# Two experts' outputs produced in token order, and the first half's query products ahead of the last expert unit

## The diff under test

The second product of experts 0 and 1 is taken with tokens on the partitions: four matmuls of a 128-token tile against the weight in place of one over 512 tokens. The gate is then a value per partition, read from `gate_`, and VectorE adds gate times output onto the residual tiles x2 in one operation per tile, eight tiles per expert. The two transfers of 512 KB of late gate rows, their multiplications and sums go. The transposes of the residual x2 into the experts' bank move from expert 3's units to expert 7's. The bank of a half is then the finished sum, and ScalarE copies it to yT (an alias of xT's storage), one copy of 512 columns for the first half and two of 256 for the second. The query products of the first half are put before the last unit's second product; the maximum over the queries of a half is a step of its own, ahead of the statistics of the second half. Two groups of weight transposes come three units later.

```diff
@@ sync
-                if k == RING - 1:
-                    for late in range(LATE):
-                        sp.dma_start(late_rows[late], gates[late:late + 1, :].broadcast_to([128, TOKENS]))\
-                            .then_inc(late_in[late], 16)
@@ scalar
+            def experts_columns(h, k):
+                evac(yT[:, k], bank[2 + h][:, k.start - h * HT:k.stop - h * HT], y_done,
+                     UNITS - 2 * FC * (HALVES - 1 - h), yT_ready)
...
             for p in range(GATED, UNITS):
                 if split(UNIT[p][0]):
                     high(p)
+                if p + 2 == UNITS - 1:
+                    experts_columns(0, slice(0, HT))
                 if GATED + NB <= p + 2 < UNITS:
                     gelu(p + 2)
-                if p in (20, 22):
-                    weight_columns((p - 20) // 2)
+                if p in (23, 25):
+                    weight_columns((p - 23) // 2)
+            for k in range(TPB):
+                experts_columns(1, slice(HT + k * TPB * D, HT + (k + 1) * TPB * D))
             act.wait_ge(pb_in, 16)
             act.wait_ge(tg_ready, 1)
             act.activation(wp_t[:, :], B("wpT"), ACT.Copy, scale=tg[:, G_XATTN1:G_XATTN1 + 1]).then_inc(wp_ready, 1)
@@ vector
-            def late_gate(k, h): ...
-            def late_sum(h): ...
-            def experts_sum(h): ...
+            def late_add(e, h):
+                dve.wait_ge(gate_ready, h + 1)
+                dve.wait_ge(xn_act, by_act(4))
+                if e == 0:
                     dve.wait_ge(y0_ready, h + 1)
+                    dve.wait_ge(late_gated, h + 1)
                 else:
                     dve.wait_ge(y_done, GATED)
+                for t in range(TILES):
+                    n = h * TILES + t
+                    src = y0[:, n * D:(n + 1) * D] if e == 0 else bank[h][:, t * D:(t + 1) * D]
+                    last = dve.scalar_tensor_tensor(out=x2[:, n, :], in0=src, scalar=gate_[:, n, e:e + 1],
+                                                    in1=x2[:, n, :], op0=ALU.mult, op1=ALU.add)
+                last.then_inc(late_gated, 1)
...
-                elif p in (13, 14):
-                    late_gate(1, p - 13)
-                elif p in (LAST, LAST + 1):
-                    late_gate(0, p - LAST)
-                elif p in (LAST + 2, LAST + 3):
-                    late_sum(p - LAST - 2)
-                elif p == UNITS - 4:
-                    experts_sum(0)
+                elif p in (17, 18):
+                    late_add(1, p - 17)
+                elif p in (24, 25):
+                    late_add(0, p - 24)
...
             experts_statistics(0)
-            experts_sum(1)
             q_values(0)
+            q_max(0)
             experts_statistics(1)
             q_less_max(0)
             q_values(1)
+            q_max(1)
             q_less_max(1)
@@ tensor
-                mm(bank[h][:, :], raw(e)[:, k], ge[p % NB][:, :], start=c == 0, stop=c == FC - 1).then_inc(y_done, 1)
+                for t in range(TILES):
+                    last = mm(bank[h][:, t * D:(t + 1) * D], ge[p % NB][:, t * D:(t + 1) * D], raw(e)[:, k],
+                              start=c == 0 and t == 0, stop=c == FC - 1 and t == TILES - 1)
+                last.then_inc(y_done, 1)
...
             def experts_to_tokens(h):
-                pe.wait_ge(yT_ready, h + 1)
                 for t in range(TILES):
+                    pe.wait_ge(yT_ready, 1 + (1 + t // TPB) * h)
...
             for p in range(GATED, UNITS):
                 if p == UNITS - 3:
                     experts_to_tokens(0)
+                if p == UNITS - 1:
+                    query_products(0)
+                if UNIT[p][0] == EXPERTS - 1:
+                    experts_residual(UNIT[p][1], range(2 * UNIT[p][2], 2 * UNIT[p][2] + 2))
                 y_unit(p)
                 if p + NB < UNITS:
                     z_unit(p + NB)
-                if p in (17, 19):
-                    weight_columns((p - 17) // 2)
+                if p in (20, 22):
+                    weight_columns((p - 20) // 2)
...
             pe.wait_ge(const_late, 1)
-            pe.wait_ge(wT_ready, 2)
-            query_products(0)
             experts_to_tokens(1)
```

More of the change, by code:

```diff
@@ L183, in build @@
         x4T = sb("x4T", [128, TOKENS])
-        late_rows = [t[:, :, :].rearrange("p t d -> p (t d)") for t in (xn, x4)]
-        y1 = x4T
         wb_max = sb("wb_max", [128, 3 * IC * NBLK])
@@ L268, in build @@
         gates_out = [sem(f"gates_out{h}") for h in range(HALVES)]
-        late_in = [sem(f"late_in{e}") for e in range(2)]
-        pv_read, y0_ready, late_gated = map(sem, ("pv_read", "y0_ready", "late_gated"))
+        pv_read, y0_ready, late_gated, qmax_ready = map(sem, ("pv_read", "y0_ready", "late_gated", "qmax_ready"))
         wq0_ready, s_biased, s_bias_mm, s_bias_ready = map(
@@ L1029, in low @@
                                   ALU.subtract).then_inc(lo_done, 1)
-            def late_gate(k, h):
-                dve.wait_ge(late_in[k], 16)
-                if k == 0:
+            def late_add(e, h):
+                dve.wait_ge(gate_ready, h + 1)
+                dve.wait_ge(xn_act, by_act(4))
+                if e == 0:
                     dve.wait_ge(y0_ready, h + 1)
-                    dve.tensor_tensor(half(y0, h), half(y0, h), half(late_rows[0], h), ALU.mult).then_inc(late_gated, 1)
+                    dve.wait_ge(late_gated, h + 1)
                 else:
                     dve.wait_ge(y_done, GATED)
[L1038 to L1049, removed]
+                for t in range(TILES):
[4 more added lines that the diff above has]
+                last.then_inc(late_gated, 1)
             def projection_weights():
@@ L1103, in q_values, with q_max @@
                 n.then_inc(q_read, 1)
+            def q_max(h):
+                dve.wait_ge(q_read, h + 1)
+                dve.tensor_reduce(qmax[h][:, :], by_head(qe[h]), X, ALU.max).then_inc(qmax_ready, 1)
             def q_less_max(h):
-                dve.wait_ge(q_read, h + 1)
-                link(dve.tensor_reduce(qmax[h][:, :], by_head(qe[h]), X, ALU.max))
+                dve.wait_ge(qmax_ready, h + 1)
                 dve.tensor_tensor(by_head(qe[h]), by_head(qe[h]), qmax[h][:, :].unsqueeze(2).broadcast_to(wide),
@@ L1481, in y_first @@
                     pe.wait_ge(y0_ready, h + 1)
-                mm(bank[h][:, :], raw(e)[:, k], ge[p % NB][:, :], start=c == 0, stop=c == FC - 1).then_inc(y_done, 1)
+                for t in range(TILES):
+                    last = mm(bank[h][:, t * D:(t + 1) * D], ge[p % NB][:, t * D:(t + 1) * D], raw(e)[:, k],
+                              start=c == 0 and t == 0, stop=c == FC - 1 and t == TILES - 1)
+                last.then_inc(y_done, 1)
             def experts_residual(h, which):
+                pe.wait_ge(late_gated, LATE * HALVES if h else LATE * HALVES - 1)
                 for t in which:
@@ L1497, in y_unit @@
                     last = three(bank[2 + h][:, :], w_hi[e][:, k], w_lo[e][:, k], h_hi[p % NB][:, :],
-                                 h_lo[p % NB][:, :], start, stop, (lo_done, split_count(p)),
-                                 (lambda: experts_residual(h, range(2 * c, 2 * c + 2))) if e == LATE + 1 else None)
+                                 h_lo[p % NB][:, :], start, stop, (lo_done, split_count(p)))
                 else:
@@ L1517, in experts_to_tokens, with query_products @@
                 last.then_inc(yN_mm, 1)
+            def query_products(h):
+                pe.wait_ge(wqc_ready, 1)
+                pe.wait_ge(wT_ready, 2)
+                pe.wait_ge(yT_ready, 1 + HALVES * h)
+                for t in range(TILES):
+                    last = mm(bank[h][:, t * D:(t + 1) * D], half(yT, h)[:, t * D:(t + 1) * D], wqc[:, :],
+                              start=True, stop=True)
+                last.then_inc(q_mm, 1)
             def gate_columns(h):
@@ L1557, in _ @@
                     z_unit(p + NB)
-                if p in (17, 19):
-                    weight_columns((p - 17) // 2)
+                if p in (20, 22):
+                    weight_columns((p - 20) // 2)
             def key_products(k):
                 pe.wait_ge(k1_soft, 3)
-                pe.wait_ge(yT_ready, k + 1)
+                pe.wait_ge(yT_ready, 1 + HALVES * k)
                 rows_ = slice(k * CTX, (k + 1) * CTX)
```

## The computation

```
# second block: gate is zero but for two experts of each token
for e in range(8):
    h = gelu(tokens @ w1[e].T)
    y = h @ w2[e].T
    out = out + gate[:, e:e + 1] * y
x = x + tanh(g_ffn[0]) * out
# third block, q, of layernormed tokens, 16 heads of 8 channels
q = softmax(heads(layernorm(x) @ Wq.T + bq))
```

## Where the time went without the edit

| what | value |
|---|---|
| time, median of 3 runs | 134.69 us |
| time of the profiled execution | 134.73 us |
| its span in the profile | 132.9 us |
| TensorE busy | 113.7 us, 86% |
| VectorE busy | 113.7 us, 86% |
| ScalarE busy | 82.0 us, 62% |
| GpSimd busy | 33.1 us, 25% |
| mean granted TensorE clock | 0.957 of full speed |
| the chain that ended last, by engine | PE 58%, DVE 20%, issue 9%, ACT 5%, POOL 4% |

### Its profile

How to read it: one execution, slowest core, us unless ns; L and a number is a source line. 1 busy time by engine, 2 the same in 40 slices (tenths; PEclk the granted TensorE clock), 3 DMA queues, 4 the chain that set the end, 5 groups by cost and what they waited for, 6 DMA issues and landing times.

```text
span 132.9 us, 1955 instructions
## 1 busy us (share of the span) xinstructions
PE 113.7 (86%) x582; PEld 81.7 (61%) x582; DVE 113.7 (86%) x330; ACT 82.0 (62%) x161; POOL 33.1 (25%) x58
## 2 busy tenths in 40 slices
PE   6999989999999999999999999875999930069990
PEld 4777867457656787887665777764888500046670
DVE  5788989799998999969969698889698999798972
ACT  3345385827765867698337053476768999990830
POOL 2005801240348900033000295635011040101000
PEclk9999999999999999999999999999999997557998
DMA  4898000000229933232000000000000000000004
GB/s 127 249 406 360 32 0 0 0 0 5 79 94 305 351 107 94 90 79 79 0 5 0 0 0 2 0 0 5 2 0 0 0 2 0 0 0 0 0 5 158
DMA packets 4413, 8.76 MB, mean 66 GB/s; under 512 B 417, under 2 KB 1825, under 8 KB 4146
## 3 DMA queue, kind: packets, MB, share of 16 engines
q1 hardware_dynamic: 4400, 8.63, 19.0%
q10 hardware_dynamic: 2, 0.00, 0.0%
HBM read 8.07 MB, written 0.56 MB: 65 GB/s over the span
## 4 chain that ended last, share of the span: by engine, by line
PE 58%; DVE 20%; issue 9%; ACT 5%; POOL 4%; DVEq 0%; POOLq 0%; ACTq 0%
PE bank L1502 8%; PE bank L1451 6%; PE bank L1453 6%; PE bank L1456 5%; PE bank L1482 4%; PE bank L1329 4%; DVE amax_u L1193 3%; PE bank L1355 3%; DVE amax_g L1193 3%; PE bank L1349 2%; PE bank L1350 2%; PE bank L1686 2%; DVE hidden L1238 2%; PE bank L1335 2%; DVE nx L1243 2%
## 5 line engine op out<-in xcount | busy, mean ns | idle before, releaser
L582 ACT ACTIVATE hidden<-bank 128x512 f32<-128x512 f32 x32 | 18.5, 595 | 15.7 <-PE bank L1456 15.6
L1329 PE MATMUL bank<-zero 128*128 128x256 f16 x112 | 17.8, 314 | 11.7 <-ACT ng L730 10.2
L1329 PEld LDWEIGHTS bank<-zero 128*128 128x128 f16 x112 | 12.2, 112 | 15.6 <-ACT ng L730 11.0
L1451 PE MATMUL bank<-xhi,we_hi 128*128 128x512 f32 x32 | 17.1, 533 | 0.0
L1453 PE MATMUL bank<-xhi,we_lo 128*128 128x512 f32 x32 | 12.6, 394 | 0.0
L428 POOL TENSOR_TENSOR rstd<-var,neg_half 128x4 f32<-128x4 f32 x7 | 7.1, 1014 | 20.6 <-DVE var L786 20.5
L1456 PE MATMUL bank<-xlo,we_hi 128*128 128x512 f32 x32 | 12.0, 396 | 0.0
L1502 PE MATMUL bank<-hidden,wexp 128*128 128x512 f32 x24 | 11.9, 592 | 0.0
L441 POOL TENSOR_TENSOR we_lo<-wexp,we_hi 128x256 fp32r<-128x256 f32 (+1 forms) x8 | 8.0, 1006 | 11.8 <-DVE gate L957 8.6
L1028 DVE TENSOR_TENSOR low_parts<-hidden,high_parts 128x512 fp32r<-128x512 f32 x12 | 9.5, 789 | 0.9 <-ACT high_parts L588 0.8
L1022 DVE TENSOR_TENSOR hidden<-hidden,q_exp 128x512 f32<-128x512 f32 x12 | 8.8, 745 | 0.8 <-DMA q_exp<-gates 0.5
(11 more groups left out here) (282 smaller groups left out, 293.1 us busy)
## 6 DMA issues: line engine op xcount, KB each, us to landing
wexp<-in_experts SPq DMA_DIRECT2D x2, 1024.0 KB, 9.2
q_exp<-gates SPq DMA_DIRECT2D x6, 256.0 KB, 3.2
q_soft<-gates SPq DMA_DIRECT2D x6, 256.0 KB, 3.4
wq<-in_lpbq SPq DMA_DIRECT2D x1, 576.0 KB, 11.2
stream<-in_x SPq DMA_DIRECT2D x2, 256.0 KB, 4.5
xn<-gates SPq DMA_DIRECT2D x1, 512.0 KB, 6.2
x<-gates SPq DMA_DIRECT2D x1, 512.0 KB, 7.0
pa<-in_packa SPq DMA_DIRECT2D x1, 325.5 KB, 3.1
```

Source lines behind the costliest of these rows:

```text
L582: act.activation(ge[p % NB][:, :], bank[4 + p % NB][:, :], ACT.Gelu).then_inc(gelu_done, 1)
L1329: mm(bank[b][:, 0:256], zero16[:, 0:128], zero16[:, 0:256], start=True, stop=True)
L1451: mm(out_, w_hi[e][:, k], half(xhi, h), start=True, stop=False)
```

## Forecast, written ahead of the run

The prediction took TensorE to bound the expert units and all to be serial from the second half's queries on. A loss of about 1.6 us there became 134.69 plus about 1.5, so 136.2 us, range 134.9 to 137.3.

## Timing with the edit

Slower: a run takes 1.7% more time than it did.

The changed kernel takes 137.19 us, median of 4 runs (136.97 to 137.45), against 134.74 us (134.51 to 135.24): a ratio of 1.0174, 95% interval 1.0142 to 1.0206. Run again unchanged in the last experiment it took 136.69 us, ratio 1.0139 (1.0103 to 1.0175).

A forecast was written before the change was run, and what follows sets the result against it.

The forecast's parts named there:

- later end of the last unit: End of the expert units on TensorE: moves from 74.03 to about 75.15 us, perhaps 0.2 less.
- the loss behind it: From the last unit's end to the second half's queries: ScalarE's late constants and table load add 0.6 us.
- the expert units are bound by TensorE, so VectorE's work there is worth nothing: Expert units: TensorE sets the time, so removing VectorE work and transfers there gains nothing by itself.
- on TensorE little changes: Expert units: four-tile second products cost eight units 0.24 us more; the residual's transposes only change place.
- Moved query products: End of the expert units: the first half's query products put 0.89 us in front of the last unit's end.
- Four-tile products: Second products on TensorE: 0.89 us as four tiles against 0.86 as one matmul, 0.24 us for eight units.
- A gain of 0.2 us from a weight split on GpSimd: Expert units: the split no longer disturbs a VectorE operation that TensorE waits for, perhaps 0.2 us gained.
- ScalarE's order: Behind the last unit: copies, then constants and Exp table load, 2.0 us more; kv_raw at 77.7 us, not 76.15.
- The maximum taken early saves nothing: VectorE behind the last unit: the first half's reciprocals stand behind the second half's queries, so the early maximum gains nothing.
- from there all is serial, about 1.6 us is lost: From the second half's queries on VectorE, everything follows in series, so about 1.6 us is lost.
- The 1.6 us at the second half's queries: VectorE: these queries wait for GpSimd's rstd and go from 78.92 to about 80.5 us.
- The strongest way to the other side: Table load and late adds cost nothing, early first-half queries and maximum outweigh the moved products: about 134.2 us.

## Review

### Why the prediction was right in its direction and short in size

**Main cause.** The expert units end later, and nothing behind them makes up for it. From the first expert product to the end of the last unit the kernel before takes 54.45 us; the changed kernel takes 56.32 us in one trace, and 57.41 in another, in which a 16 KB write took 3.0 us instead of 1.6 and TensorE waited 1.1 us for gate rows. Of the 1.87 us in the trace with the short write, 0.9 are the query products put ahead of the last unit: put back, they give 0.85 us of the expert units again (136.63 us in all, against 137.19 and 136.69 for the changed kernel), and moved ahead in the kernel before they alone make it 136.16 us against 134.67. Another 0.7 us are VectorE's additions of expert 1, which make TensorE wait for low parts (the remainders of split hidden values, which VectorE makes for a unit's last product): with one tile of four added the units took 56.70 us and not 57.41, both with the long write, and with the query products put back, spreading expert 1's additions one per unit took them from 55.47 to 54.74 us. The rest is 0.21 us for the four-tile products and 0.27 for gate rows that still come late, less 0.2 for a wait that the change removed. These add up to the 1.87 us, so nothing is left over for the moved transposes of the residual and of the weights. The shares are read from lengths in one trace of each kernel. The medians with one thing undone (136.77 us with ScalarE's constants ahead of its last copies, 136.63 with the query products put back, 136.57 with one tile of four added) lie too near the changed kernel's own 136.69 to show them. Clear of the noise are 135.54 against 136.69 us, with the query products put back, expert 1's additions spread out and ScalarE's constants first, and 136.16 against 134.67 us, for the move of the query products in the kernel before.

**The direction and the forecast time** (slower, 136.2 us with a range of 134.9 to 137.3; measured 137.19, and 136.69 again) held, the time at the edge of the range, but that is in part luck, since two errors in the sum worked against each other. The later end of the last unit was put at about 1.0 us and was 1.87 (2.96 with the long write); the loss behind it was put at 0.6 us and was 0.2.

**Step that failed first: "the expert units are bound by TensorE, so VectorE's work there is worth nothing", and "on TensorE little changes".** The first is true of work taken away and was wrongly used for work put in. VectorE had 0.2 us of slack per unit of 1.40 us, and 2.06 us of additions came into two neighbouring units. I read VectorE's total, which falls from 113.7 to 112.7 us, and not the place. The last unit's end was forecast at 75.0 to 75.15 us and came at 76.58, and at 75.91 in the trace with the short write.

**Moved query products: 0.89 us ahead of the last unit.** Right, by 0.92 us in the kernel before and 0.85 in the changed one. The median of the kernel before rose by 1.49 us with the move alone; 1.07 of it are in the lengths of its trace, and what the rest is stays open.

**Four-tile products: 0.24 us for eight units.** Right: the first second product behind these units starts 19.68 us after the first expert product, and 19.47 in the kernel before, so 0.21 us in all. These products were not run alone. With the query products put back, the additions spread out and ScalarE's order mended, the expert units still take 0.29 us more than before; beside the 0.21 us this has 0.27 for gate rows that come late, a wait that the forecast didn't have, and the gain of the next step.

**A gain of 0.2 us from a weight split on GpSimd that no longer meets a VectorE operation.** It came as forecast. In the kernel before, the split ran from 61.02 to 62.15 us, and VectorE's subtraction for the low parts, begun at 61.49, took 1.21 us and not 0.68. TensorE's product that waits for it stands in the chain as:

```profile
62.80 0.45 PE bank L1355
```

The other products of this kind take 0.23 us there, and in the changed kernel this one does too, so 0.2 us are gained. It was small beside the new wait.

**ScalarE's order: the projection constants and the table load behind the last copies.** The mechanism is in the trace: 2.57 us from the last unit's end to kv_raw, forecast 2.7. The term was oversized as a loss, though. Before, 2.12 us passed there as well, filled by TensorE's work, and with the constants and the table load put ahead of the copies, and nothing else, kv_raw came 0.73 us sooner while 0.39 of it went again to GpSimd and VectorE meeting each other, so that it is worth about 0.3 us. The table load took 1.28 us and the next activation came 0.01 us behind it. The Trainium skill's "ScalarE: Activation LUTs", section "What ACT_TABLE_LOAD costs", gives 1283 ns for the load, which agrees, and 1380 ns of drain on top, which this trace does not show.

**"The maximum taken early saves nothing; from there all is serial, about 1.6 us is lost."** Not all is serial. The stretch from the last unit to the reciprocals of the first half costs only 0.2 us more than before (8.13 against 7.94 us). From kv_raw to the reciprocals it is even 0.26 us shorter: the second half's queries start 2.89 us after kv_raw and not 2.77, but the reciprocal follows 2.67 us after them and not 3.05. Before, VectorE waited 0.25 us there for TensorE's sums of the first half, and in the changed kernel these are there in time. The maximum taken early is not the reason: with the query products moved in the kernel before, and the maximum in its old place, the reciprocal came 2.67 us behind the queries too. The 1.6 us at the second half's queries were a true reading of a position, but 1.0 of them were the later end of the last unit, and the other 0.6 shrank to 0.2. The strongest way to the other side, 134.2 us, did not come about: with the query products behind the last unit, expert 1's additions one per unit and ScalarE's constants ahead of its copies, and nothing left out, the kernel took 135.54 us, ratio 1.0061 (1.0028 to 1.0093), so the kernel before was still faster.

**What stays open.** How often the long write occurs, and whether the change makes it likelier. From the write's issue to the next issue it was 3.03 and 1.57 us in the changed kernel, 3.27, 1.81, 3.26 and 2.05 us in four variants of it, and 1.47 us both in the kernel before and in its variant. With the rows made independent of that write (all taken from the first half's gates) the kernel took 137.20 us, no less, but in its one trace the first expert product began 0.55 us later than in the changed kernel's second trace, so this run does not settle it. That leaves up to 1.1 us of single executions, and an unknown part of it in the medians.

### What to carry to other kernels

In a stretch that TensorE bounds, ask of added VectorE work how much slack one unit has and how large one piece is: eight additions in two units cost 0.7 us, and one per unit over eight units did not hold TensorE up. Work moved ahead of the last instruction of a stretch delays all that hangs on it, and takes away the work that hid the hand-over to another engine: 0.89 us of products moved cost 1.1 us by the lengths in the trace. Judge by lengths between events that all traces share, since the starts of one program differ from execution to execution.

### What the runs showed of the hardware

One 16 KB write with a wait for its end took from 1.47 to 3.27 us in otherwise like executions. The first expert product started between 19.17 and 20.14 us, in kernels whose program up to there is the same. And one GpSimd power operation over 128x4 values took 1.00 us alone, but 1.38 and 1.52 us when it began while VectorE ran a subtraction with two operands in SBUF. In the kernel before the order was the other way: the subtraction began at 78.31 us, 0.49 us after the power operation, and neither was longer (0.69 and 1.00 us).
